# Projection stage of a recurrent block: work of a tile laid over three rounds, x rows recomputed, six x buffers

**Profile.** The page is one execution under the profiler, slowest core; times in us unless marked ns, Lnnn a source line. Parts: engine busy times, 40 slices in busy tenths (PEclk is TensorE's granted clock), DMA queues, the critical chain, the costliest instruction groups (busy, mean ns, idle before and its releaser), DMA issues.

```text
span 2087.4 us, 34351 instructions; the slowest of 8 cores (2052.2 to 2087.4 us)
## 1 busy us (share of the span) xinstructions
PE 1763.5 (84%) x14027; PEld 1105.3 (53%) x14029; DVE 876.8 (42%) x1655; ACT 695.4 (33%) x1355; POOL 223.5 (11%) x381
## 2 busy tenths in 40 slices
PE   1899999998988888667999999999999759988833
PEld 1454444445555554226445555555555659987733
DVE  3858444457777535654322222222222362223023
ACT  2520000002222524554124454454567553320311
POOL 0000000000000110001010010011000112221204
PEclk9999999999999999889999999999999769999976
DMA  7975151436564557989345455458532666999997
GB/s 201 288 205 162 45 113 31 104 86 141 128 142 102 94 109 190 194 163 166 64 81 91 81 116 88 81 92 161 92 61 45 138 146 131 218 214 215 218 160 103
DMA packets 79767, 274.38 MB, mean 131 GB/s; under 512 B 9554, under 2 KB 19794, under 8 KB 75506
## 3 DMA queue, kind: packets, MB, share of 16 engines
q0 software_dynamic: 47776, 193.62, 50.8%
q1 hardware_dynamic: 31540, 77.63, 12.2%
q10 hardware_dynamic: 288, 0.86, 0.1%
HBM read 401.70 MB, written 51.38 MB: 217 GB/s over the span
## 4 chain that ended last, share of the span: by engine, by line
PE 38%; DMA 14%; DVE 6%; ACT 4%; issue 3%; another core or an unknown queue 0%; POOL 0%; SPq 0%; DVEq 0%; ACTq 0%; POOLq 0%
PE ps L1664 11%; PE ps L1660 10%; PE ps L2062 9%; DMA b_ring<-wu 5%; DMA b_xp<-x_all 3%; DMA b_xr<-xs_rows 2%; DMA out_own<-b_y,b_oi 2%; PE ps L1022 1%; PE ps L1718 1%; PE ps L1720 1%; PE ps L1743 1%; PE ps L1745 1%; DVE b_fk L1865 1%; ACT b_xn L1516 1%; DVE b_vg L1870 1%
## 5 line engine op out<-in xcount | busy, mean ns | idle before, releaser
L727 PE MATMUL ps<-b_ring,b_xn 128*128 128x512 bf16 x1664 | 372.9, 382 | 3.2 <-DVE b_kl L796 3.2
L1808 ACT ACTIVATE b_pb<-ps 128x384 bf16<-128x384 f32 x464 | 220.1, 488 | 290.1 <-PE ps L1720 236.3
L1022 PE MATMUL ps<-b_xn,b_ring 128*128 128x256 bf16 (+1 forms) x1536 | 266.0, 328 | 1.5 <-DVE b_v L814 1.5
L2167 POOL DMA_DIRECT2D b_ring<-wu x233 | 124.6, 542 | 1322.8 <-PE ps L727 382.6
L1664 PE MATMUL ps<-b_ring,b_xn 128*128 128x512 bf16 x1024 | 249.8, 379 | 19.1 <-DVE b_vg L1870 13.0
L1660 PE MATMUL ps<-b_xn,b_ring 128*128 128x512 bf16 x1024 | 258.3, 379 | 7.1 <-DVE b_fk L1865 5.1
L727 PEld LDWEIGHTS ps<-b_ring,b_xn 128*128 128x128 bf16 x1664 | 161.4, 99 | 191.8 <-issue 11.6
L1022 PEld LDWEIGHTS ps<-b_xn,b_ring 128*128 128x128 bf16 x1536 | 150.3, 99 | 93.2 <-DVE b_v L814 2.0
L2120 DVE TENSOR_TENSOR b_x<-ps,b_x 128x384 f32<-128x384 f32 x128 | 70.7, 557 | 230.9 <-PE ps L2062 226.2
L2062 PE MATMUL ps<-b_h,b_ring 128*128 128x0 bf16 x2048 | 136.8, 230 | 33.0 <-DMA b_ring<-wu 29.1
L2062 PE MATMUL ps<-b_x2n,b_ring 128*128 128x0 bf16 x2048 | 134.7, 230 | 29.2 <-ACT b_h L2098 13.5
(11 more groups left out here) (204 smaller groups left out, 2245.9 us busy)
## 6 DMA issues: line engine op xcount, KB each, us to landing
b_ring<-wu POOLq DMA_DIRECT2D x233, 512.0 KB, 11.2
wb<-wu POOLq DMA_DIRECT2D x56, 512.0 KB, 7.0
b_ring<-wb POOLq DMA_DIRECT2D x56, 512.0 KB, 40.2
b_xb<-x_all SPq DMA_DIRECT2D x22, 1024.0 KB, 13.1
b_tab<-tabf SPq DMA_DIRECT2D x16, 768.0 KB, 5.8
b_tk<-tabk SPq DMA_DIRECT2D x40, 256.0 KB, 6.4
b_xp<-x_all SPq DMA_DIRECT2D x24, 256.0 KB, 8.9
out_own<-b_yo SPq DMA_DIRECT2D x24, 256.0 KB, 6.8
```

What stands on the lines that cost most here:

```text
L727: i = pe.matmul(b.ps[n % 4][:], b.xn[:, ct, t * P:(t + 1) * P], w[:, (ct % 4) * 512:(ct % 4) * 512 + 512], start=(ct == 0), stop=(ct == CT ...
L1022: i = pe.matmul(ps[:, 0:cw], wt[:, ct * P:(ct + 1) * P], b.xn[:, ct, r.L * P + c0:r.L * P + c0 + cw], start=(ct == 0), stop=(ct == CT - 1))
L1808: act.activation(b.pb[ti % 6][:, 0:cw], b.ps[2 + ti % 2][:, 0:cw], AF.Exp).then_inc(s["ex"], c.up("ex", ti))
L2167: pool.dma_start(out=b.ring[slot][:], in_=w_in).then_inc(s[w], c.up(w, key, 16))
```

**Old kernel.**

- time, median of 3 runs: 2096.35 us (2092.64 to 2194.91)
- the profiled execution's own time: 2089.17 us
- span of core 7 (slowest), core 0: 2087.4 us, 2078.6 us
- spans of the eight cores: 2052.2 to 2087.4 us
- busy on core 7: PE, VectorE, ScalarE: 84%, 42%, 33%
- PE, VectorE, ScalarE busy in core 0's s3, of 217 us: 166, 122, 95 us
- mean traffic of core 0 in s3: 187 GB/s

**Reference program.**

```python
xn = layernorm(x)                                     # (4, 2048, 2048)
yn = groupnorm(retention(xn @ w_qkv)) * gn_weight + gn_bias
s  = (silu(xn @ w_g) * yn) @ w_proj                   # PJ
d  = argmax(xn @ w_router.T)                          # a path for each token
out0 = xn + simple_bias
out1 = xn + (xn @ w_down.T) @ w_up.T                  # low rank, R = 32
out2 = transformer_layer(xn)                          # the FFN path
g  = silu(where(d == 0, out0, where(d == 1, out1, out2)))
out = x + s * g
```

**Change tried.** PE forms the low-rank product two tiles early. ScalarE computes the rows of xn from x (`rows`), in place of a load from memory, three rounds ahead, and takes silu one round ahead. VectorE's `z` runs two rounds ahead and its output one round behind, in place in the x buffer, of which there are six. Loads of x are issued four rounds ahead, and stores one round behind. GpSimd's loads for the column blocks 2 and 3 and the first FQ units wait for PE's progress instead of the free slot alone.

```diff
 act_s3:
+        def rows(n):
+            act.wait_ge(s["xl%d" % (n % 6)], c.at("xl%d" % (n % 6), n))
+            act.activation(b.xnp[n % 2][:], b.xp[n % 6][:], AF.Identity, bias=b.nm[:, t:t + 1],
+                           scale=b.rs[:, t:t + 1]).then_inc(s["xa"], c.up("xa", n))
+        rows(0)
+        rows(1)
+        silu(0)
+        rows(2)
         for n in range(N):
-            act.wait_ge(s["z"], c.at("z", n))
-            if n >= 2:
-                act.wait_ge(s["sgd"], c.at("sgd", n - 2))
-            act.activation(b.g[n % 2][:], b.z[n % 2][:], AF.Silu).then_inc(s["gl"], c.up("gl", n))
-            while k < len(todo) * (n + 1) // N:
+            silu(n + 1)
+            rows(n + 3)
+            while k < len(todo) * n // N:
                 self.act_norm(act, k, todo[k])
                 k += 1
             act.wait_ge(s["pj"], c.at("pj", n))
...
             act.activation(b.so[n % 3][:], b.ps[n % 3][:], AF.Copy).then_inc(s["scp"], c.up("scp", n))
 pe_s3:
+        low(0)
+        low(1)
         for p in range(4):
             for t in range(r.OT):
                 n = p * r.OT + t
...
+                low(n + 2)
 dve_s3 (gate: b.z from b.xnp and the low-rank product, waits for "xa"; out: b.sx, then x + b.sx in b.xp):
+        gate(0)
+        gate(1)
+        for n in range(N):
+            gate(n + 2)
+            out(n - 1)
+            while k < len(todo) * (n + 1) // N:
+                self.dve_norm(dve, k, todo[k])
+                k += 1
+        out(N - 1)
 sp_s3:
         def load(n):
...
+            x = n % 6
+            if n >= 6:
+                sp.wait_ge(s["out%d" % x], c.at("out%d" % x, n - 6))
             sp.dma_start(out=b.xp[x][:], in_=d["x_all"][...]
-        for n in range(min(3, N)):
+        for n in range(4):
             load(n)
         for n in range(N):
...
             sp.wait_ge(s["scp"], c.at("scp", n))
             sp.dma_start(out=d["s_rows"][...], in_=b.so[x][:]
...
-            if n + 3 < N:
-                load(n + 3)
+            if n:
+                store(n - 1)
+            if n + 4 < N:
+                load(n + 4)
+        store(N - 1)
 pool_units:
+            if key[0] == "PJ" and key[1] >= 2 or key[0] == "FQ" and key[1] < 4:
+                p, q = key[1:] if key[0] == "PJ" else (4, key[1])
+                if q:
+                    n = (p - 1) * r.OT + (q * r.OT + 3) // 4 - 1
+                    pool.wait_ge(s["pj"], c.at("pj", n))
```

More of the change, by code:

```diff
@@ L549, in __init__ @@
         self.z = [m.new(f"z{i}", [P, 512], BF16) for i in range(2)]
-        self.g = [m.new(f"g{i}", [P, 512], BF16) for i in range(2)]
+        self.g = [m.new(f"g{i}", [P, 512], BF16) for i in range(3)]
+        assert m.top <= z3e
         m.top = gap
@@ L556, in __init__ @@
         self.so += [m.new(f"so{i}", [P, 512], BF16) for i in range(1, 3)]
-        self.xp = [m.new(f"xp{i}", [P, 512], F32) for i in range(3)]
-        self.xnp = [m.new(f"xnp{i}", [P, 512], BF16) for i in range(3)]
-        self.yo = [m.new(f"yo{i}", [P, 512], F32) for i in range(3)]
+        self.xp = [m.new(f"xp{i}", [P, 512], F32) for i in range(6)]
+        self.xnp = [m.new(f"xnp{i}", [P, 512], BF16) for i in range(2)]
         m.top = z2
@@ L1420, in pe_s3, with low @@
         pe.wait_ge(s["tsd"], c.at("tsd", r.pidx[("TS", r.OT - 1, 1)]))
+        def low(n):
+            if n >= 4 * r.OT:
+                return
+            p, t = divmod(n, r.OT)
+            if n >= 2:
+                pe.wait_ge(s["z"], c.at("z", n - 2))
+            pe.matmul(b.ps[3 + n % 2][:], b.lrm[:, t * P:(t + 1) * P],
+                      b.wup[:, p * 512:(p + 1) * 512], start=True,
+                      stop=True).then_inc(s["u"], c.up("u", n))
+        low(0)
+        low(1)
         for p in range(4):
@@ L1446, in act_s3, with silu @@
         k = 0
-        for n in range(N):
-            act.wait_ge(s["z"], c.at("z", n))
-            if n >= 2:
-                act.wait_ge(s["sgd"], c.at("sgd", n - 2))
-            act.activation(b.g[n % 2][:], b.z[n % 2][:], AF.Silu).then_inc(s["gl"], c.up("gl", n))
-            while k < len(todo) * (n + 1) // N:
+        def rows(n):
+            if n >= N:
+                return
+            t = r.L + n % r.OT
+            act.wait_ge(s["xl%d" % (n % 6)], c.at("xl%d" % (n % 6), n))
+            act.activation(b.xnp[n % 2][:], b.xp[n % 6][:], AF.Identity, bias=b.nm[:, t:t + 1],
+                           scale=b.rs[:, t:t + 1]).then_inc(s["xa"], c.up("xa", n))
+        def silu(n):
+            if n >= N:
+                return
+            act.wait_ge(s["z"], c.at("z", n))
+            if n >= 3:
+                act.wait_ge(s["sgd"], c.at("sgd", n - 3))
+            act.activation(b.g[n % 3][:], b.z[n % 2][:], AF.Silu).then_inc(s["gl"], c.up("gl", n))
+        rows(0)
+        rows(1)
+        silu(0)
+        rows(2)
+        for n in range(N):
+            silu(n + 1)
+            rows(n + 3)
+            while k < len(todo) * n // N:
                 self.act_norm(act, k, todo[k])
@@ L1459, in act_s3 @@
             act.activation(b.so[n % 3][:], b.ps[n % 3][:], AF.Copy).then_inc(s["scp"], c.up("scp", n))
+        while k < len(todo):
+            self.act_norm(act, k, todo[k])
+            k += 1
     def dve_s3(self, dve):
@@ L1465, in dve_s3, with gate @@
         k = 0
-        for n in range(N):
-            x = n % 3
+        def gate(n):
+            if n >= N:
+                return
             dve.wait_ge(s["u"], c.at("u", n))
-            dve.wait_ge(s["xl%d" % x], c.at("xl%d" % x, n))
+            dve.wait_ge(s["xa"], c.at("xa", n))
             if n >= 2:
@@ L1472, in dve_s3, with out @@
             st = n % r.OT
-            dve.scalar_tensor_tensor(b.z[n % 2][:], b.xnp[x][:], b.kp[:, st:st + 1], b.ps[3 + n % 2][:],
+            dve.scalar_tensor_tensor(b.z[n % 2][:], b.xnp[n % 2][:], b.kp[:, st:st + 1], b.ps[3 + n % 2][:],
                                      op0=ALU.mult, op1=ALU.add).then_inc(s["z"], c.up("z", n))
-            while k < len(todo) * (n + 1) // N:
-                self.dve_norm(dve, k, todo[k])
-                k += 1
+        def out(n):
+            if n < 0:
+                return
             dve.wait_ge(s["scp"], c.at("scp", n))
@@ L1481, in dve_s3 @@
                 dve.wait_ge(s["yd"], c.at("yd", n - 1))
-            dve.tensor_tensor(b.sx[:], b.so[x][:], b.g[n % 2][:], op=ALU.mult
+            dve.tensor_tensor(b.sx[:], b.so[n % 3][:], b.g[n % 3][:], op=ALU.mult
                               ).then_inc(s["sgd"], c.up("sgd", n))
             dve.wait_ge(s["sgd"], c.at("sgd", n))
[L1485 to L1488, removed]
+            dve.wait_ge(s["xl%d" % (n % 6)], c.at("xl%d" % (n % 6), n))
+            xp = b.xp[n % 6][:]
+            dve.tensor_tensor(xp, xp, b.sx[:], op=ALU.add).then_inc(s["yd"], c.up("yd", n))
+        gate(0)
[5 more added lines that the diff above has]
+                self.dve_norm(dve, k, todo[k])
+                k += 1
+        out(N - 1)
     def norm_steps(self):
@@ L1532, in load, with store @@
                          ).then_inc(s["xl%d" % x], c.up("xl%d" % x, n, 16))
-        for n in range(min(3, N)):
+        def store(n):
+            p, t = divmod(n, r.OT)
+            x = n % 6
+            sp.wait_ge(s["yd"], c.at("yd", n))
+            sp.dma_start(out=d["out"][t * P:(t + 1) * P, p * 512:(p + 1) * 512], in_=b.xp[x][:]
+                         ).then_inc(s["out%d" % x], c.up("out%d" % x, n, 16))
+        for n in range(4):
             load(n)
@@ L1541, in sp_s3 @@
                          ).then_inc(s["so%d" % x], c.up("so%d" % x, n, 16))
-            sp.wait_ge(s["yd"], c.at("yd", n))
-            sp.dma_start(out=d["out"][t * P:(t + 1) * P, p * 512:(p + 1) * 512], in_=b.yo[x][:]
-                         ).then_inc(s["out%d" % x], c.up("out%d" % x, n, 16))
-            if n + 3 < N:
-                load(n + 3)
+            if n:
[3 more added lines that the diff above has]
+        store(N - 1)
     def width(self, ap, k):
@@ L1691, in rows_landed @@
             e.wait_ge(s["so%d" % x], c.at("so%d" % x, n))
+        for x in range(6):
+            n = max(q for q in range(N) if q % 6 == x)
             e.wait_ge(s["out%d" % x], c.at("out%d" % x, n))
@@ L2274, in sp @@
         self.sp_s5(sp)
-        for x in range(3):
-            n = max(q for q in range(4 * r.OT) if q % 3 == x)
+        for x in range(6):
+            n = max(q for q in range(4 * r.OT) if q % 6 == x)
             sp.wait_ge(s["out%d" % x], c.at("out%d" % x, n))
```

**Forecast.** A serial ring through the x load was taken to bound core 0's projection stage: 36 rounds of 7.8 us (281 us) plus 22 us gave 303 for 217, +86; about 77 us reach the end: 2173 us, range 2125 to 2205.

**Outcome.** Slower: a run takes 4.3% more time than it did.

The changed kernel takes 2185.95 us (median of 4 runs, 2181.64 to 2194.47), against 2098.63 us for the kernel before (median of 4): a ratio of 1.0431, 95% interval 1.0383 to 1.0479.

The account below looks back on a forecast made before the run.

Parts of the forecast that it names:

- The ring through the x load: Projection stage, core 0: from copy to copy nothing may overlap, 7.8 us a round against 5.4 us before.
- the landing: Arrival of the x tile after its load is issued, in series in each round; taken as 4.4 us with less traffic.
- the stage: The projection stage, where the change acts; on core 0 ten row tiles, 40 rounds, forecast 303 us for 217.
- the lead: Part of core 0's projection stage; with the four rounds that do not load, put at some 22 us more.
- The rows operation: ScalarE's computing of the rows of xn, in series in each round; taken like the copy, 0.6 us.
- Nothing behind the stage gives time back: Behind the projection stage: no loss is recovered; of core 0's +86 us about 77 us reach the end.
- The six-tile cores: Cores with six row tiles: 20 loading rounds at some 8.9 us in the projection stage, losing about 45 us.
- the intended gain: Projection stage: cutting the old ring of waits; if the new ring doesn't bind, core 0 saves some 40 us, kernel 2056 us.
- The old waits between VectorE, ScalarE and PE: Projection stage before the change: a ring of short waits that, with late x tiles, bound a round of 5.4 us.

**Why the prediction was right, and where its terms were off.**

**The ring through the x load: right, and the main cause of the 4.3% of loss.** The prediction said that the load of x tile n+4, issued behind the copy that ends ScalarE's round n and used at the start of its round n+1, puts two issues, the landing, the rows, the normalisation and the copy in series. In the trace of the changed kernel a round of core 0 reads exactly so. ScalarE waits 205.8 us for x in 37 places where VectorE had waited 37.6 us in 8, and SyncE waits 275.5 us for the copy. With nothing changed but that ScalarE computes the rows one round later, so that the load has a round of slack, the kernel took 0.9964 of the time before instead of 1.0431 (2086.43 us instead of 2185.95), and the stage on core 0 207.5 us instead of 315.9 (212.0 before the change). With the load issued ahead of the two stores it took 2154.37 us, 32 us less, where 36 rounds times 0.9 us had been worked out. With the load issued ahead of the wait for the copy it took 2131.56 us, and the wait turned up on SyncE as 171 us for the store of the buffer to land. So three ways to loosen the same ring gave three gains. The sums made ahead of them missed by 26 us for the first (99 us gained, 126 expected), and by 1 us and 9 us for the others, whose intervals are 30 and 37 us wide.

**The size: near, with two errors that partly cancel.** Predicted were 303 us for a stage of 217 on core 0, +86 us; it became 331 us, +114. The other way, core 0 got some time back behind the stage, and core 6, the slowest afterwards, had had more time to spare. The 303 us were 36 rounds of 7.8 us and 22 us for the lead and the four rounds without a load; the trace has 36 rounds of 8.42 us and 28 us beside them.
- The mis-sized term is the landing. It was taken as 4.4 us in a lighter stage; from issue to the start of the rows it was 5.05 us on the mean (the median landing was 5.2 us), 23 us over 36 rounds. With traffic down from 187 to 106 GB/s the median fell only from 6.0, so most of it isn't queueing for bandwidth that a lighter stage frees. The shortest was 3.1 us. The Trainium skill ("DMA: Bandwidth & Descriptors", section "Anatomy of one DMA — SWDGE (gpsimd) path") puts a fixed 2.0 us on a DMA that GpSimd issues, mostly for its completion. This load is issued by SyncE; the 3.1 us for 256 KB doesn't contradict that figure, but no run here separates the parts.
- The rows operation was taken like the copy, 0.6 us; it took 0.81 us. That cost nothing, as instructions that follow one another on ScalarE overlap a little (the rows start at 862.31 us, the normalisation behind them at 863.03): rows, normalisation and copy took 2.49 us together where 2.48 had been summed.
- The lead and the four other rounds were 6 us longer than the 22 us. PE's first projection now stands behind the third low-rank product, which waits for the first x tile, the rows and `z`. It started at 753.5 us instead of 741.4, 12 us later; the first tiles took up to 15.8 us to land.

**"Nothing behind the stage gives time back": not so on every core.** On core 0 the next stage began 116 us later than before (its first matmul at 1069.6 instead of 953.6 us), but the core ended only 100.2 us later. The last matmul of the feed-forward layer came 103 us later (2144.0 instead of 2040.7), so most of the 16 us came back in the stages between. The same comparison gives 119 and 122 us on core 2, 119 and 105 us on core 4, 118 and 114 us on core 6, and 54.5 and 39.2 us on core 7. These are single executions; the span of core 0 alone varies by some 15 us over the runs of one kernel, and the cause wasn't looked for. Core 6, the slowest core after the change, got only 4 us back, but it had been 22 us ahead of the slowest core before, not 9 us as core 0. So the slowest core went from 2087.4 to 2179.8 us, +92 where +77 was forecast.

**The six-tile cores: right in kind.** 45 us of loss were forecast; core 7's stage went from 145.3 to 196.0 us, and the spans of the four cores grew by 26 to 40 us.

**Where the intended gain went.** The old waits between VectorE, ScalarE and PE were really there: before, PE waited on core 0 for VectorE's `z` ahead of the low-rank product (us in total, times, longest):

```profile
PE ps L1426 <- DVE a_z L1473: 46.0, 17, 10.7
```

With the x load relaxed and all other parts of the change kept, the time is 0.9964 of the time before (0.9936 to 0.9991), so the remaining parts bring 0.6% at most. PE still waits 43 us for `z` there, for `z` now needs the rows, and the rows the x tile: ScalarE waits 95 us for it, and in part that is because loads wait for stores to land in the buffer they share (23 us on SyncE). The later start of the first projection costs another 12 us. On core 7 that kernel's stage is 114.9 us instead of 145.3, but an even core is the slowest there (core 0 with 2081.7 us, 2078.6 before). Pacing the weight loads isn't what cost the time: without the pacing that same kernel took 2093.69 us, not less.

**What to carry to other kernels.**

Count a prefetch distance from the event that issues the load to the instruction that uses it, on the engines' own order, not from the indices: "four tiles ahead" was here less than one round, since the load hung behind the last instruction of one round and its user stood near the head of the next. When a software pipeline is made deeper, write down each ring of waits (each closed path of waits from a round to a later one) with its lag in rounds, and divide its length by that lag; the largest quotient is the new round, however idle the engines are. Here it was 8.4 us over one round, then, with the rows one round later, 10.8 us over two. Count the wait for a buffer's store to land as well when loads and stores share the buffer. A falling DMA share together with a growing wait for DMA says latency in series, not bandwidth.

**What the runs showed of the hardware.**

The landing of a 256 KB load follows the traffic of the stage only in part: 5.2 us at the median with the DMA engines at a share of 0.48, 6.4 us at 0.72, 6.0 us at 0.81 in the kernel before. What its own queue holds just ahead counts too: at the same share of 0.48 it was 4.5 us when it was issued before the two stores instead of after them. A store of 256 KB kept the next load into its buffer waiting 5.0 us (171 us in 34 rounds). A DMA issue on SyncE took 0.33 us when the queue had been idle, 0.43 to 0.45 us right behind another.

The clock of TensorE fell with the gaps. Over the stage on core 0 the granted clock was 0.83 in the changed kernel; it is 0.91 before, and 0.94 when the rows are computed one round later. After PE had waited 5.4 us for `z`, the matmuls of a group of 16 began 0.43 us apart (at 857.5 us, 0.21 us further on in the group); after a wait of 1.2 us the group at 864.9 us ran at 0.21 us from its start. These are the levels of 1.2 and 2.4 GHz. It agrees with the Trainium skill ("TensorE: Matmul & The Clock Gate", section "Part 1: The HAM clock gate"), which says that the engine falls to the lower clock after idling. It cost little here: PE is 1.9% of the chain of waits that ended last in the stage.
